# Work reordered slot by slot, a ring of five states, and nine states by DMA in a fused FFN-Mamba-FFN layer

### Which function is being tuned?

```python
x = x + 0.5 * ffn(layernorm(x))
x = x + mamba(layernorm(x))
x = x + 0.5 * ffn(layernorm(x))

def ffn(x):                      # W_up, W_gate [2048, 512], W_down [512, 2048], made ternary
    return (silu(x @ wu.T) * (x @ wg.T)) @ wd.T

def mamba(resid):                # E = 1024 channels, N = 16 states
    r = rmsnorm(resid) * norm_w
    skip, x_in = r @ W_skip, r @ W_in
    x = silu(causal_conv4(x_in) + conv_b)
    delta = softplus(x @ W_delta_1 @ W_delta_2 + b_delta_2)
    Bm, Cm = x @ W_B, x @ W_C
    h = h * exp(delta[:, :, None] * A) + (delta * x)[:, :, None] * Bm[:, None, :]   # over time
    y = einsum("ben,bn->be", h, Cm)
    return resid + ((y + x * W_D) * silu(skip)) @ W_out
```

### What was edited?

GpSimd, ScalarE and VectorE each get lists of slots in which one piece of work stands at the end of the slot (`UB_LATE`, `ELEM_LATE`, `EXP_LATE`, `Y_LATE`) or at its start (`Y_EARLY`). The table of jobs of the loop is another one, and the drain gets its own. The ring `h` has five places instead of four; the product with C is written over the state, and the accumulating DMA reads it from the ring, so a place is free when this DMA has landed. In each chunk nine steps go that way. The far tap of the second half's convolution moves from ScalarE and GpSimd to VectorE, and one subtraction `hl` of sixteen from GpSimd to VectorE. In the fill the first matmuls wait for half of the gate matrix only, and the down matrix is made ternary in eight pieces. In the drain each half of the last chunk is stored when it is done. `UB_ON_DVE` and `Z_ON_DVE` are empty, so what hangs on them does nothing.

```diff
 LOOP_SLOTS = [
-    ["T1_0", "T1_1", ("OM_0", 0, 4)],
+    ["T1_1", "T1_0", ("OM_0", 0, 4)],
     ["U1_0", "G1_0", "U1_1", "G1_1"],
     ["U1_2"],
     ["G1_2", "D2_2", "U1_3"],
     ["G1_3", "D2_3", "YT_2"],
-    ["YT_3", "U1_4", "G1_4", ("OM_1", 0, 1), "U1_5"],
-    [("OM_1", 1, 2), "G1_5", ("OM_0", 4, 5)],
-    [("OM_0", 5, 8), "U1_6", "G1_6", ("DN1_0", 0, 1)],
-    [("DN1_0", 1, 2)],
-    ["U1_7", "G1_7", ("DN1_0", 2, 9)],
-    [("DN1_1", 0, 1), ("OM_1", 2, 8)],
-    [("DN1_0", 9, 14), ("DN1_1", 1, 2)],
-    [("DN1_1", 2, 11)],
-    [("DN1_0", 14, 16), "T2_0"],
-    [("DN1_1", 11, 16), ("SK_0", 0, 2), ("SK_1", 0, 2)],
-    [("SK_2", 0, 2)],
-    ["T2_1"],
-    [("SK_3", 0, 2), "Tp_1", "Tp_0"],
-    ["U2_0", "G2_0"],
-    [("IN_2", 0, 2), ("IN_3", 0, 2)],
-    ["YT_0", "U2_1", ("IN_0", 0, 2)],
-    ["YT_1", "G2_1", "U2_2"],
-    [("IN_1", 0, 1), "G2_2", ("IN_1", 1, 2)],
+    ["U1_4", "YT_3", "G1_4"],
+    ["U1_5", ("OM_0", 4, 5), "G1_5"],
+    [("OM_1", 0, 3), ("OM_0", 5, 6), "U1_6", ("OM_0", 6, 7)],
+    ["G1_6"],
+    [("OM_1", 3, 5), ("OM_0", 7, 8), "U1_7", ("DN1_0", 0, 4), ("OM_1", 5, 6)],
+    ["G1_7", ("DN1_0", 4, 5), ("DN1_1", 0, 1), ("DN1_0", 5, 6), ("DN1_1", 1, 2)],
+    [("DN1_0", 6, 9), ("OM_1", 6, 8)],
+    [("DN1_1", 2, 8), ("DN1_0", 9, 16)],
+    [("DN1_1", 8, 10)],
+    [("DN1_1", 10, 16), "T2_1", "T2_0", ("SK_0", 0, 1)],
+    [("SK_0", 1, 2)],
+    [("SK_1", 0, 2), ("SK_2", 0, 2)],
+    [("SK_3", 0, 2), "Tp_1", "U2_0"],
+    ["Tp_0", "G2_0", ("IN_2", 0, 2)],
+    ["U2_1", ("IN_3", 0, 2)],
+    ["G2_1", "YT_0", ("IN_0", 0, 2)],
+    ["YT_1", "U2_2"],
+    ["G2_2", ("IN_1", 0, 2)],
     ["U2_3", "G2_3", "U2_4"],
-    [("DN2_0", 0, 3), "G2_4", "U2_5"],
-    [("DN2_0", 3, 6), "DB", "G2_5"],
-    ["DT", ("DN2_0", 6, 8), "U2_6"],
-    ["D2_0", "D2_1"],
-    ["G2_6", "U2_7", ("DN2_0", 8, 9), "G2_7"],
-    [("DN2_1", 0, 12), ("DN2_0", 9, 12)],
-    [("DN2_0", 12, 16), ("DN2_1", 12, 16)],
+    ["G2_4", ("DN2_0", 0, 5), "U2_5"],
+    [("DN2_0", 5, 6), "G2_5", "DB"],
+    [("DN2_0", 6, 7), "DT", "U2_6"],
+    ["D2_0", "G2_6", "D2_1"],
+    ["U2_7", ("DN2_0", 7, 8), "G2_7"],
+    [("DN2_1", 0, 11)],
+    [("DN2_0", 8, 16), ("DN2_1", 11, 16)],
     [],
 ]
...
+DRAIN_SLOTS = [
+    [("OM_0", 0, 4)],
+    [],
+    [],
+    [],
+    ["YT_2"],
+    ["YT_3", ("OM_1", 0, 1)],
+    [("OM_1", 1, 2), ("OM_0", 4, 5)],
+    [("OM_0", 5, 8)],
+    [],
+    [],
+    [("OM_1", 2, 8)],
...
-PLAN = {"fill": FILL_SLOTS, "first": FIRST_SLOTS, "loop": LOOP_SLOTS, "last": LAST_SLOTS, "drain": LOOP_SLOTS}
+PLAN = {"fill": FILL_SLOTS, "first": FIRST_SLOTS, "loop": LOOP_SLOTS, "last": LAST_SLOTS, "drain": DRAIN_SLOTS}
...
-FAR_ON_POOL = [1]
+FAR_ON_POOL = []
 NBANK = 4
 DELAY = 4
 AHEAD, U_AHEAD = 2, 3
-RING = 4
+RING = 5
 ACTS = 2
-XD_0 = 3
-XD_1 = 11
+UB_ON_DVE = []
+Z_ON_DVE = []
+LOW_ON_DVE = {1: [6], 2: []}
+UB_LATE = [3, 8, 15, 16, 17, 22, 23, 24, 26]
+ELEM_LATE = [22, 31]
+EXP_LATE = [0, 2, 3, 7, 9, 10, 12, 13, 18, 19, 23, 27]
+Y_EARLY = [2, 6, 10, 13, 15, 24, 28]
+Y_LATE = [12]
+XD_0 = 0
+XD_1 = 8
+DOWN_AT = [2, 3, 3, 4, 4, 5, 5, 6]
 NEXT_LN_FILL = 19
 NEXT_LN = 29
-MASK_1 = 6
-MASK_0 = 28
-MASK_H = 1
-ELEM = [3, 8, 11, 15, 17, 22, 27, 31]
-ELEM_FIRST = [4, 7, 11, 13, 15, 19, 21, 22, 27, 31]
-ELEM_LAST = [3, 6, 8, 10, 15, 23, 27, 30]
+MASK_1 = 7
+MASK_0 = 26
+MASK_H = 0
+ELEM = [3, 9, 11, 15, 17, 18, 22, 27, 31]
+ELEM_FIRST = [3, 9, 11, 15, 17, 18, 22, 27, 31]
+ELEM_LAST = [3, 9, 11, 15, 17, 18, 22, 27, 31]
...
-        hc = sb("hc", [P, HE, CH])
...
+                    if ph == "drain":
+                        sp.dma_start(out_dram[i - 1, :, t, :], xs[:, (i - 1) % XSLOTS, t, :]).then_inc(out_stored, 16)
...
-                if s == 0 or q > planes_of(s - 1):
-                    need(pool, bb_loaded[q % 2], 16 * planes_loaded(i, q))
                 if s % N == 0:
                     if S:
-                        u_of(i, half, S)
+                        u_of(i, half)
                     need(pool, u_ready, 2 * i + half + 1)
                     need(pool, x0_ready, 2 * i + half + 1)
+                if s in UB_ON_DVE:
+                    return
+                need(pool, bb_loaded[q % 2], 16 * planes_loaded(i, q))
                 used = S - RING
                 if S >= RING and not is_elem(used // STEPS, used % STEPS):
                     need(pool, hT_ready, 2 * rows_before(used // STEPS, used % STEPS) + 2)
                 elif S >= RING:
-                    need(pool, times_c, elems_before(used // STEPS, used % STEPS) + 1)
+                    need(pool, elem_added, 16 * (elems_before(used // STEPS, used % STEPS) + 1))
                 need(pool, carry_saved, used + 1)
                 go()
-                pl.tensor_tensor(h[:, s % RING, :, :], u[:, :, :],
-                                 bb[:, planes_of(s) % 2, s % PLANES:s % PLANES + 1, :].broadcast_to([P, HE, CH]),
+                g = ub_before(i, s, False)
+                pl.tensor_tensor(h[:, (STEPS * i + s) % RING, :, :], u[:, :, :],
+                                 bb[:, q % 2, s % PLANES:s % PLANES + 1, :].broadcast_to([P, HE, CH]),
                                  ALU.mult).then_inc(ub_step, 1)
-                need(pool, ub_step, S + 1)
-                pl.tensor_tensor(h[:, s % RING, :, 0], h[:, s % RING, :, 0], a0[:, half, :, n], ALU.add).then_inc(ub_ready, 1)
+                need(pool, ub_step, g + 1)
+                pl.tensor_tensor(h[:, (STEPS * i + s) % RING, :, 0], h[:, (STEPS * i + s) % RING, :, 0], a0[:, half, :, n], ALU.add).then_inc(ub_ready, 1)
 
             def state_times_c(i, s):
 
@@ -752,13 +811,14 @@
                 k = g % ELEM_PLANES
                 need(pool, c_loaded[k], 16 * (g // ELEM_PLANES + 1))
                 need(pool, scanned, 2 * S + 2)
+                need(pool, carry_saved, S + 1)
+                go()
+                hs = h[:, S % RING, :, :]
+                pl.tensor_tensor(hs, hs, cplane[:, k:k + 1, :].broadcast_to([P, HE, CH]), ALU.mult).then_inc(times_c, 1)
+                need(pool, xw_ready, 2 * i + half + 1)
                 need(pool, elem_added, 16 * g)
-                go()
-                pl.tensor_tensor(hc[:, :, :], h[:, s % RING, :, :], cplane[:, k:k + 1, :].broadcast_to([P, HE, CH]),
-                                 ALU.mult).then_inc(times_c, 1)
-                need(pool, xw_ready, 2 * i + half + 1)
                 need(pool, times_c, g + 1)
-                pool.dma_start(xw[:, half * HE:(half + 1) * HE, :], hc[:, :, :], accum_op=ALU.add).then_inc(elem_added, 16)
...
-                    step = step_of(ph, i, s + U_AHEAD)
-                    if step:
-                        u_times_b(*step)
-                    step = step_of(ph, i, s)
-                    if step and is_elem(*step):
-                        state_times_c(*step)
+                    coming, done = step_of(ph, i, s + U_AHEAD), step_of(ph, i, s)
+                    if coming and s not in UB_LATE:
+                        u_times_b(*coming)
+                    if done and is_elem(*done) and s not in ELEM_LATE:
+                        state_times_c(*done)
...
+                    if coming and s in UB_LATE:
+                        u_times_b(*coming)
+                    if done and is_elem(*done) and s in ELEM_LATE:
+                        state_times_c(*done)
...
-                    step = step_of(ph, i, s + AHEAD)
-                    if step:
-                        exps(*step)
+                    coming = step_of(ph, i, s + AHEAD)
+                    if coming and s not in EXP_LATE:
+                        exps(*coming)
...
+                    if coming and s in EXP_LATE:
+                        exps(*coming)
+                    if ph == "fill" and s == HALF_SLOT:
+                        sum_abs(2, 3)
...
-            ternary(1, 3, HALF_COLS, HALF_COLS)
             x_low("fill", -1, 1, 0)
             x_low("fill", -1, 1, 1)
-            scale(2)
...
+            ternary(1, 3, HALF_COLS, HALF_COLS)
+            def scale_down():
+
+                scale(2)
...
+            def hidden_low(ph, i, kind, p):
+
+                need(ve, hh_ready, PAIRS * ffn_run(ph, i, kind) + p + 1)
+                need(ve, hl_ready, PAIRS * ffn_run(ph, i, kind) + p)
+                v.tensor_tensor(hl[:, 2 * p:2 * p + 2, :], act[:, p % ACTS, :].rearrange("q (f t) -> q f t", f=2),
+                                hh[:, 2 * p:2 * p + 2, :], ALU.subtract).then_inc(hl_ready, 1)
...
+                    for kind, p in hidden_units(ph, s - 1):
+                        if p in LOW_ON_DVE[kind]:
+                            hidden_low(ph, i, kind, p)
...
+                    done = step_of(ph, i, s - 1)
+                    if done and s in Y_EARLY:
+                        y_add(ph, *done)
                     for name in results(ph, s, late=False):
                         use(ph, i, name)
-                    step = step_of(ph, i, s - 1)
-                    if step:
-                        y_add(ph, *step)
```

(138 more changed lines are left out.)

37 lines of the change are left out of this document (23 added, 14 removed).

### What did one profiled run look like?

How to read it: one execution, slowest core, us unless ns; L and a number is a source line. 1 busy time by engine, 2 the same in 40 slices (tenths; PEclk the granted TensorE clock), 3 DMA queues, 4 the chain that set the end, 5 groups by cost and what they waited for, 6 DMA issues and landing times.

```text
span 2938.7 us, 51656 instructions
## 1 busy us (share of the span) xinstructions
PE 2657.0 (90%) x17527; PEld 2054.0 (70%) x17527; DVE 2534.3 (86%) x3233; ACT 1900.3 (65%) x4428; POOL 2412.7 (82%) x2179
## 2 busy tenths in 40 slices
PE   4776899999999999999999999999999999999778
PEld 4555677776867777686777768677777867777555
DVE  6377899898889999898988989899998989899892
ACT  6375767666676766667676666767666676766651
POOL 1178888888898898989888898998989898897991
PEclk9888899999999999999999999999999999999898
DMA  7022222222222212222222131222213222221320
GB/s 261 31 60 69 62 53 69 49 53 72 51 70 53 70 46 55 73 51 69 53 65 50 48 80 44 71 58 64 51 49 79 48 69 57 65 51 48 87 55 15
DMA packets 91260, 185.22 MB, mean 63 GB/s; under 512 B 12220, under 2 KB 30456, under 8 KB 90488
## 3 DMA queue, kind: packets, MB, share of 16 engines
q1 hardware_dynamic: 72280, 113.76, 12.1%
q0 software_dynamic: 18720, 68.17, 11.8%
HBM read 104.82 MB, written 8.91 MB: 39 GB/s over the span
## 4 chain that ended last, share of the span: by engine, by line
PE 61%; POOL 12%; DVE 8%; ACT 5%; issue 5%; DMA 3%; POOLq 0%; DVEq 0%; ACTq 0%
PE ps L1560 20%; PE ps L1571 14%; PE ps L1583 10%; PE ps L1522 8%; POOL h L743 6%; PE ps L1632 5%; DVE h L1294 4%; DMA xw<-hc 3%; POOL hc L757 2%; PE ps L1593 2%; ACT ps L990 2%; DVE xc L1367 1%; POOL u L850 1%; POOL hl L842 1%; PE ps L1613 1%
## 5 line engine op out<-in xcount | busy, mean ns | idle before, releaser
L743 POOL TENSOR_TENSOR h<-u,bb 128x1024 f32<-128x1024 f32 x512 | 1247.1, 2436 | 82.5 <-PE ps L1522 36.7
L990 ACT ACTIVATE ps<-delta,a_neg 128x255 f32<-128x255 f32 x2048 | 877.0, 470 | 537.8 <-DVE h L1294 536.3
L1294 DVE TENSOR_TENSOR_SCAN h<-ps,h 128x512 f32<-128x512 f32 x1024 | 1189.5, 1203 | 27.3 <-ACT ps L990 13.2
L1560 PE MATMUL ps<-xh,q_up 128*128 128x256 f16 x2048 | 466.7, 275 | 38.0 <-DVE xl L1233 29.7
L1560 PE MATMUL ps<-xh,q_gate 128*128 128x256 f16 x2048 | 466.1, 274 | 28.4 <-DVE xw L1400 28.4
L1323 DVE SCALAR_TENSOR_TENSOR y<-ps,ccur,y 128x512 f32<-128x512 f32 x700 | 487.6, 737 | 1.7 <-PE ps L1522 1.1
L1522 PE MATMUL ps<-ident,h 128*128 128x128 f32 x3056 | 413.7, 278 | 64.0 <-DVE y L1323 58.8
L1560 PE MATMUL ps<-xl,q_up 128*128 128x256 f16 x2048 | 466.6, 275 | 0.0
L1560 PE MATMUL ps<-xl,q_gate 128*128 128x256 f16 x2048 | 465.5, 274 | 0.0
L1522 PEld LDWEIGHTS ps<-ident,h 128*128 128x128 f32 x3056 | 353.8, 142 | 135.4 <-issue 59.0
L842 POOL TENSOR_TENSOR hl<-act,hh 128x512 f16<-128x512 f32 x256 | 314.1, 1231 | 148.7 <-ACT hh L1015 148.7
(11 more groups left out here) (137 smaller groups left out, 3827.5 us busy)
## 6 DMA issues: line engine op xcount, KB each, us to landing
xw<-hc POOLq DMA_DIRECT2D x130, 512.0 KB, 4.5
bb<-b_scratch SPq DMA_DIRECT2D x224, 256.0 KB, 3.1
cplane<-c_scratch SPq DMA_DIRECT2D x130, 128.0 KB, 3.1
xs<-in_L_attn_resid_dram SPq DMA_DIRECT2D x17, 512.0 KB, 3.7
out_dram<-xs SPq DMA_DIRECT2D x16, 512.0 KB, 4.2
wraw<-in_L_ffn_W_up_dram SPq DMA_DIRECT2D x4, 1024.0 KB, 9.6
wraw<-in_L_ffn_W_gate_dram SPq DMA_DIRECT2D x4, 1024.0 KB, 12.5
wraw<-in_L_ffn_W_down_dram SPq DMA_DIRECT2D x4, 1024.0 KB, 14.1
```

Of the source, the lines that this page charges most:

```text
L743: pl.tensor_tensor(h[:, s % RING, :, :], u[:, :, :], bb[:, planes_of(s) % 2, s % PLANES:s % PLANES + 1, :].broadcast_to([P, HE, CH]), ALU. ...
L990: ins = ac.activation(abar[r][:, e, 1:], delta[:, k, 1:], ACT.Exp, scale=a_neg[:, k, n:n + 1])
L1294: v.tensor_tensor_scan(hr, abar[r].rearrange("p e t -> p (e t)"), hr, 0.0, ALU.mult, ALU.add).then_inc(scanned, 1)
L1560: ins = te.matmul(pp[:, f * CH:(f + 1) * CH], w[:, d, col:col + P], part[:, d, :], start=(d == 0 and part is xh), stop=(d == DB - 1 and pa ...
```

### How long did it take before?

| | before |
|---|---|
| time, median of three | 2941.11 us |
| time of the profiled execution | 2940.29 us |
| its span | 2938.7 us |
| TensorE busy | 2657.0 us (90%) |
| VectorE busy | 2534.3 us (86%) |
| GpSimd busy | 2412.7 us (82%) |
| ScalarE busy | 1900.3 us (65%) |
| chain that ended last, by engine | PE 61%, POOL 12%, DVE 8%, ACT 5%, issue 5%, DMA 3% |

### Faster or slower?

The kernel now needs 1.8% less time.

The changed kernel takes 2888.18 us, the median of four runs (2884.44 to 2889.66), against 2940.92 us of the kernel before on the same chip (four runs, 2938.22 to 2942.51): a ratio of 0.982, 95% interval 0.9803 to 0.9837, or 52.7 us less.

What follows compares the result with a forecast made beforehand. TensorE was taken as the bound, busy 161.16 of 170.73 us per chunk. Less TensorE work (16 us), fewer waits (39) and fill with end store (5) made 60 us, 2941 to 2881 us; given as 2885 us, range 2842 to 2938 us.

Steps and rivals of the forecast that it cites:

- the waits: TensorE's 9.57 us of waiting per chunk: a quarter to a third gained, 2.6 us a chunk, 39 us over 15 chunks.
- the sum: Whole kernel: 16 us TensorE work, 39 us waits and 5 us fill and end store, 60 us off 2941 us.
- TensorE's work: Loop: a ninth DMA state leaves out eight transposes, 1.06 us per chunk, 16 us over some 15 chunks.
- The fill: Before the first up-projection: start after half the gate matrix, 46.5 instead of 54.44 us; 4 of 8 us counted.
- the store by halves: End of the kernel: storing the last chunk in halves was counted as 1 us gained.
- The rival: Ring places held until DMA lands, plus four VectorE taps, cost 1.5 us a chunk net: about 2960 us; slower 0.13.
- a relief of GpSimd: Loop: GpSimd loses one subtraction and the 2.34 us far-tap addition, gains a 2.36 us product; load about unchanged.

### Why was the prediction right, and where it was not?

The time was forecast at 2885 us, within 2842 to 2938 us, and measured at 2888.18 us against 2940.92 us before. The total fits partly by luck: in the profiled executions the loop gained 68.6 us where 55 us were forecast, and fill and tail lost 12.5 us where a gain of 5 us was forecast, so two misses cancelled each other.

**Main cause of the gain: the order of work inside the slots on ScalarE and GpSimd, together with the table of jobs it is fitted to.** With all order lists emptied, but for one slot of ScalarE's, the changed kernel took 3020.14 us, 132 us more, with the old table of jobs 2946.71 us, 58.5 us more, and with both undone 2983.18 us. So neither brings the gain alone: with either undone the kernel is slower than the one before, by 2.75% without the orders and by 0.24% with the old table. With GpSimd's lists alone emptied it took 2955.94 us, with ScalarE's alone 2981.56 us; VectorE's were not tried alone. The gain shows as fewer waits of TensorE, 101.3 us to 64.8 us over 11 chunks. The forecast had the waits as the larger part of the gain, 39 of 60 us, and that held.

**Size of the waits.** They were put at 2.6 us a chunk, a guess of a quarter to a third of 9.57 us; the traces show 3.3 us. The size was a guess that came close, and which waits would go was not named. The runs show two of them. With GpSimd's lists emptied (2955.94 us) VectorE waits 29.0 us over 11 chunks for the accumulating DMA, against 0.7 us. With ScalarE's list emptied (2981.56 us) TensorE waits 46.2 us for `xl`, against 7.8 us, since ScalarE had the exponentials of a state in front of the copy into `xh` and sat behind VectorE's scan. The wait for the DMA alone does not decide the time: with the old table of jobs it is 2.9 us, and the kernel is still no faster than before.

**The clock was missing from the sum.** A wait of TensorE cost more than its own length. In the kernel before, after waits of 2.73 and 0.91 us, the granted clock was 0.50, and matmuls that otherwise take 0.27 us took 0.42 us; such a fall came in 9 of the 11 chunks, and in none of the changed kernel. An estimate from TensorE's busy time is 1 us a chunk: it fell by 20.4 us over 11 chunks, and the transposes that are left out are 9.1 us of it. With all order lists emptied the 11 chunks of the changed kernel lost 77.9 us of idle time and 29.9 us of busy time on the same matmuls.

**TensorE's work.** The term was 1.06 us a chunk and 16 us in all, over some 15 chunks, for the transposes that the ninth DMA state leaves out. With eight states in the loop's 14 chunks the kernel took 2898.83 us, so the state is worth 10.7 us: right in kind, and forecast half as large again as it is. The busy time of the transposes fell by 9.1 us over 11 chunks (278.52 to 269.41 us), 0.83 us a chunk. TensorE's busy time fell by 1.86 us a chunk in all; the rest is mostly the clock, and most of it stands in the skip and input projections. Their 1408 matmuls took 330.21 us before and 317.77 us after. In a chunk of the kernel before in which the clock did not fall, the 64 matmuls on `w_in` took 14.58 us, as in the changed kernel; in the next one, with the clock at 0.98 over the chunk, they took 15.78 us.

**The fill missed.** It was to give 4 us, since the first matmuls could start 8 us earlier. They did start 7.9 us earlier, yet the first DB projection was evacuated at 142.7 us instead of 141.7 us. The prediction saw that the ternary work of the down matrix then lies later on VectorE, but not that this takes all of the 8 us: between 60 and 80 us VectorE is busy for 18.39 us (16.40 us before) and TensorE for 16.56 us (20.00 us before). Cut into eight pieces, that work had become 4.7 us longer as well. That these pieces alone are the cause was not run.

**The tail was missing from the sum.** A gain of 1 us was expected from the store by halves, and 11.5 us were lost. With the old lists of DMA states for the first and the last chunk the kernel took 2879.23 us and the tail 255.6 us instead of 266.0 us, against 254.5 us before the change: the nine places of the loop are poor places for the last chunk. Why they are was not shown.

**The rival did not come.** It said about 2960 us, because a ring place is held until the DMA lands and four more taps stand on VectorE. GpSimd waited 0.3 us for that DMA over 11 chunks, and TensorE's wait for the convolution went from 26.6 to 8.3 us; with the new table and the lists undone it was 28.4 us, so the taps on VectorE did not shorten it by themselves. But the mechanism is real: with a ring of four instead of five, all else as changed, the kernel took 3203.45 us, GpSimd waiting 133.0 us for the DMA over 11 chunks. With the lists and the table as they are, the fifth place is what keeps the rival away. And the change without the new table and the orders was 1.4% slower than the kernel before; what of that is the DMA states, what the taps on VectorE or the subtraction there, is open.

**A cost that the sum left out.** The subtraction moved from GpSimd to VectorE was counted as a relief of GpSimd and as nothing on VectorE. It took 2.57 us a chunk there. VectorE's busy time did not rise all the same (1711.82 and 1710.92 us over 11 chunks), since other instructions became shorter: the step behind the convolution's tanh fell from 1984 to 1459 ns on average, and the masking of `carry` from 1755 to 1243 ns, each twice a chunk.

### What carries over to other kernels?

In this kernel an engine works its list in order, so an instruction that waits for a third engine holds back a ready one behind it: in the run with ScalarE's list emptied the exponentials of one slot waited 0.93 us for the scan, and TensorE then stood 4.19 us for want of the copy behind them. Look for a pair of the kind "exponentials waiting for the scan, then the copy TensorE needs" and swap it, slot by slot, and refit the table of jobs in the same step, since here either without the other ended slower than the kernel before. Read the granted clock beside each wait of TensorE: what a wait costs can be more than its length. Lists found for the steady loop belong to the steady loop: measure first and last chunk separately, with a marker that occurs once a chunk. When a buffer is handed to a DMA instead of a copy of it, count the places until it has landed, and add one before you try it: here 3203.45 us with four became 2888.18 us with five.

### What did the runs show of the hardware?

The subtraction that moved to VectorE (`hl<-act,hh`, 128x512) took 681 ns in the fill and 2571 ns on average in the 11 chunks, longer than the 1.23 us it takes on GpSimd. The timeline of the changed kernel, for GpSimd and for VectorE (start, us):

```profile
1367.06 2.35 POOL L802 TENSOR_TENSOR h<-u,bb 128x1024 f32<-128x1024 f32 x1
```

```profile
1367.14 2.82 DVE L1511 TENSOR_TENSOR hl<-act,hh 128x512 f16<-128x512 f32 x1
```

It starts 0.08 us after GpSimd's product u*B and ends 0.55 us after that one's end, at 1369.96 us, as if it stood until GpSimd was through. The subtraction of `xl`, of the same form but with one operand in PSUM, took 685 ns on average in the same loop. The Trainium skill, in "SBUF — State Buffer", section "Who interferes with whom", says that a VectorE instruction with two SBUF inputs contends with a GpSimd instruction that reads SBUF, that the port pair they share is an exclusive lock, and that the order of issue decides who is blocked. The trace agrees: the subtraction that started 0.08 us behind the product took 2.82 us and not 0.68 us. In the kernel before, the addition-and-product behind the convolution's tanh, with both inputs in SBUF, ranged from 1212 to 2948 ns; that this has the same cause was not shown.
